# Second attention: the values' bias as a product of TensorE, their copy on ScalarE, the fourth unit of scores moved up

**Profiler page.** The page is one execution under the profiler, slowest core; times in us unless marked ns, Lnnn a source line. Parts: engine busy times, 40 slices in busy tenths (PEclk is TensorE's granted clock), DMA queues, the critical chain, the costliest instruction groups (busy, mean ns, idle before and its releaser), DMA issues. The chain is left out here.

```text
span 670.0 us, 11538 instructions
## 1 busy us (share of the span) xinstructions
PE 560.8 (84%) x3528; PEld 319.2 (48%) x3528; DVE 523.9 (78%) x1439; ACT 408.6 (61%) x1001; POOL 249.5 (37%) x277
## 2 busy tenths in 40 slices
PE   3899999999999988687897887788888878888783
PEld 2433344444344335444655554554545645545452
DVE  4678888888888657998698888788887787987503
ACT  2148977887887765564665666566656655646321
POOL 5665685464344320313313215124133232332130
PEclk9559999999999999799999999999998899999986
DMA  7100000000000000564746574564646546555720
GB/s 255 36 1 0 1 1 2 1 1 1 1 1 1 1 0 1 146 165 115 188 116 165 132 191 116 136 172 116 179 116 162 140 117 179 154 140 151 179 58 16
DMA packets 32782, 61.21 MB, mean 91 GB/s; under 512 B 9425, under 2 KB 15825, under 8 KB 32593
## 3 DMA queue, kind: packets, MB, share of 16 engines
q1 hardware_dynamic: 25808, 46.34, 25.8%
q10 hardware_dynamic: 6912, 14.14, 8.2%
HBM read 4.87 MB, written 1.05 MB: 9 GB/s over the span
## 5 line engine op out<-in xcount | busy, mean ns | idle before, releaser
L1366 ACT ACTIVATE probs<-ps,neg_max_b 128x128 f32<-128x128 f32 (+3 forms) x256 | 132.8, 525 | 119.9 <-DVE neg_max_b L1121 117.7
L1040 DVE TENSOR_REDUCE neg_max<-ps 128x1 f32<-128x512 f32 x256 | 162.7, 685 | 24.7 <-PE ps L693 22.0
L1302 ACT ACTIVATE probs<-ps 128x512 f32<-128x512 f32 x256 | 141.4, 614 | 35.8 <-PE ps L700 35.6
L1121 DVE CUSTOM_DVE_ANT_0 ps<-ps,causal_mask 128x128 f32<-128x128 f32 (+3 forms) x256 | 118.3, 504 | 47.3 <-PE ps L815 47.3
L1132 DVE STREAM_TRANSPOSE probs<-probs 128x128 f32<-128x128 f32 (+3 forms) x256 | 115.0, 488 | 0.8 <-ACT probs L1366 0.8
L815 PE MATMUL ps<-stack 64*128 64x128 f32 (+3 forms) x768 | 88.9, 350 | 22.0 <-ACT probs L1366 21.9
L815 PEld LDWEIGHTS ps<-stack 64*128 64x128 f32 x768 | 61.7, 191 | 65.5 <-ACT probs L1366 44.1
L693 PE MATMUL ps<-stack,q_stack 32*128 32x512 f32 x256 | 77.9, 524 | 9.4 <-DVE neg_max L1040 7.7
L700 PE MATMUL ps<-q_stack,stack 32*128 32x512 f32 x256 | 76.2, 501 | 1.2 <-DVE xn_lo L1076 1.2
L723 PE MATMUL ps<-probs,v_a 128*32 128x512 f32 x512 | 69.7, 616 | 4.4 <-ACT probs L1302 3.2
L693 PEld LDWEIGHTS ps<-stack,q_stack 32*128 32x128 f32 x256 | 29.5, 192 | 83.1 <-DVE neg_max L1040 62.5
(11 more groups left out here) (146 smaller groups left out, 944.2 us busy)
## 6 DMA issues: line engine op xcount, KB each, us to landing
probs<-probs SPq DMA_DIRECT2D x260, 104.0 KB, 2.5
q_stack<-probs SPq DMA_DIRECT2D x120, 104.0 KB, 2.5
probs<-probs ACTq DMA_DIRECT2D x92, 104.0 KB, 2.6
q_stack<-probs ACTq DMA_DIRECT2D x40, 104.0 KB, 2.6
v_b<-in_wb SPq DMA_DIRECT2D x1, 1536.0 KB, 7.9
x_res<-in_x SPq DMA_DIRECT2D x4, 256.0 KB, 3.8
out<-x_res SPq DMA_DIRECT2D x4, 256.0 KB, 3.3
bvb<-in_bvb SPq DMA_DIRECT2D x1, 512.0 KB, 6.9
```

Of the source, the lines that this page charges most:

```text
L1040: dve.tensor_reduce(c.neg_max[:, s % 2, j + a, qt:qt + 1], ps[:, n_bank(("N", s, i, a)), :], AX_X, ALU.max, negate=True).then_inc(c.n_free, 1)
L1121: dve.tensor_tensor_reduce(out=s, in0=s, in1=c.causal_mask[:, S - w:S], scale=-1.0, scalar=FLOAT_MAX, op0=ALU.add, op1=ALU.min, accum_out= ...
L1302: act.activation(probs(j + a, kt), ps[:, t_bank(("T", n, a)), :], ACT.Exp, scale=SCALE_A)\
L1366: act.activation(p_rows(i)[:, a, :], ps[:, 2 * (i % 2) + a, 0:w], ACT.Exp, scale=-1.0, bias=c.neg_max_b[:, h, i:i + 1], accum_out=c.sum_b[ ...
```

**Timings so far.**

| | us |
|---|---|
| median of 3 runs | 672.36 (670.07 to 673.5) |
| the profiled execution | 671.75 |
| its span | 670.0 |
| TensorE busy | 560.8 (84%) |
| VectorE busy | 523.9 (78%) |
| ScalarE busy | 408.6 (61%) |
| GpSimd busy | 249.5 (37%) |

**Reference program.**

```python
x = x + attn_a(layernorm(x))     # 16 heads of 8, softmax
x = x + ffn(layernorm(x))        # sigmoid(xr Wr) * (relu(xk Wk)^2 Wv)
x = x + attn_b(layernorm(x))     # 16 heads of 64, causal
x = x + ffn(layernorm(x))

def attn_b(y):
    QKV = y @ Wqkv_w.T + Wqkv_b
    scores = Q @ K.T / sqrt(64) + causal_mask
    m = max(scores);  z = exp(scores - m)
    S = z / (sum(z) + ghost[head])
    return (S @ V) merged over heads @ Wo_w.T + Wo_b
```

**Modification.**

- V's bias is added by TensorE: a first product of a constant (two rows of ones) with the bias split in two rows, accumulated with the three passes. ScalarE, not VectorE, copies the value tiles out of PSUM.
- The reciprocals are turned into bank 6, the bank of the product with V, after that was copied out, instead of bank 7. The last three still use bank 7.
- On TensorE the fourth unit's scores (`scores(n, 3)`) stand ahead of the output product and the turned reciprocals.
- The sums with the ghost term and their reciprocals (a power of -1) run on GpSimd.
- On ScalarE the copies of projected Q and K stand ahead of the first exponentials, and the copy of the product with V ahead of the third.
- The mixing layer's norm and the next batch's layer norm move to other steps, and the last steps are reordered.

```diff
+def split_value_bias(c, pool):
+    low = slice(HD_B, P)
+    pool.wait_ge(c.later_loaded, 8 * 16)
+    pool.tensor_copy(c.bias_rows[:], c.bvb[:]).then_inc(c.bias_high, 1)
+    pool.wait_ge(c.bias_high, 2)
+    pool.tensor_tensor(c.bias_rows[low, :], c.bvb[low, :], c.bias_rows[low, :].bitcast(F32), ALU.subtract)\
+        .then_inc(c.bias_ok, 1)
...
             def turn_reciprocals(n):
-                at = n + 3
-                p = at % PAIRS
+                if r_bank(n) == 6:
+                    pe.wait_ge(c.ob_sb, n + 1)
+                else:
+                    wait(pe, c.r_sb, n)
+                    pe.wait_ge(c.xt_ok, mix[6].k + 1)
                 pe.wait_ge(c.wide_ok, n + 1)
-                wait(pe, c.r_sb, n)
-                if at < ALL:
-                    if p in VALUE_STEPS:
-                        pe.wait_ge(c.vb_ok, values_before(at) + 2)
-                    if at + 1 < ALL:
-                        pe.wait_ge(c.qb_lo, at + 2)
                 for t in range(TILES):
-                    mm = pe.transpose(ps[:, 7, t * P:(t + 1) * P], c.a_tok[:, t, :], c.ident[:])
+                    mm = pe.transpose(ps[:, r_bank(n), t * P:(t + 1) * P], c.a_tok[:, t, :], c.ident[:])
...
             def times_values_b(n, kts):
-                    wait(pe, c.ob_sb, n)
+                    if n > 0 and r_bank(n - 1) == 6:
+                        pe.wait_ge(c.r_sb, n)
+                    else:
+                        wait(pe, c.ob_sb, n)
...
             def project_values_b(n, v):
-                three_passes(pe, ps[:, value_bank(v), :], (c.xn_hi[:, tok], c.xn_lo[:, tok]),
-                             (c.wb_hi[:, col:col + S], c.wb_lo[:, col:col + S])).then_inc(c.vb_ps, 1)
+                bank = ps[:, value_bank(v), :]
+                pe.matmul(bank, c.two_ones[:], c.bias_rows[:, half * S:(half + 1) * S], start=True, stop=False)
+                pe.matmul(bank, c.xn_hi[:, tok], c.wb_hi[:, col:col + S], start=False, stop=False)
+                pe.matmul(bank, c.xn_hi[:, tok], c.wb_lo[:, col:col + S], start=False, stop=False)
+                pe.matmul(bank, c.xn_lo[:, tok], c.wb_hi[:, col:col + S], start=False, stop=True)\
+                  .then_inc(c.vb_ps, 1)
...
             # TensorE, step_b
                 if p == 6:
+                    if b + 1 < B:
+                        pe.wait_ge(c.qb_lo, n + 2)
+                        ln_tensor(c, pe, 2, b + 1, 7)
                     m.receptance(pe, 5)
-                    if n >= 3:
-                        turn_reciprocals(n - 3)
                 if p == 7:
                     m.values(pe, 5)
+                    if b == B - 1:
+                        mix[6].turn_input(pe, 7)
+
+                scores(n, 3)
                 if n >= 4:
                     output_product_b(n - 4)
-                if p != 6 and n >= 3:
+                if n >= 3:
                     turn_reciprocals(n - 3)
-                if p == 6 and b + 1 < B:
-                    pe.wait_ge(c.r_sb, n - 2)
-                    ln_tensor(c, pe, 2, b + 1, 7)
-
-                scores(n, 3)
...
             # VectorE, step_b
                 if n >= 1:
                     turn_squares(n - 1, 3)
-                    reciprocals(n - 1)
...
                 turn_squares(n, 1)
-                if p in VALUE_STEPS:
-                    for v in (0, 1):
-                        keep_values_b(values_before(n) + v)
...
             # ScalarE, step_b
-                exponentials_b(n, 0)
                 if n + 1 < ALL:
                     high(n + 1, 0, c.qb_ps, c.qb_hi)
                     high(n + 1, 1, c.kb_ps, c.kb_hi, 5)
+                exponentials_b(n, 0)
                 exponentials_b(n, 1)
...
+                if n >= 3:
+                    keep_output_b(n - 3)
                 exponentials_b(n, 2)
                 if n >= 1:
                     exchange(act, n - 1, 3, (2, 3))
-                if n >= 3:
-                    keep_output_b(n - 3)
+                if p in VALUE_STEPS:
+                    for v in (0, 1):
+                        keep_values_b(values_before(n) + v)
...
             # GpSimd
             def widen_reciprocals(n):
+                heads = slice((2 * n) % HEADS, (2 * n) % HEADS + 2)
+                pool.wait_ge(c.s_exp, UNITS_OF_PAIR * (n + 1))
+                wait(pool, c.wide_ok, n)
+                pool.tensor_tensor(c.den_b[:], c.sum_b[:, heads, :],
+                                   c.ghost[:, heads].rearrange("p (a b) -> p a b", b=1)
+                                   .broadcast_to([P, 2, TILES]), ALU.add).then_inc(c.den_ok, 1)
+                pool.wait_ge(c.den_ok, n + 1)
+                pool.tensor_tensor(c.inv_b[:, n % 4, :, :], c.den_b[:],
+                                   c.minus_one[:].rearrange("p (a b) -> p a b", a=1).broadcast_to([P, 2, TILES]),
+                                   ALU.pow).then_inc(c.inv_ok, 1)
```

More of the change, by code:

```diff
@@ L92, in memory @@
     c.zero = c.sb("zero", [P, 1])
+    c.minus_one = c.sb("minus_one", [P, 1])
     c.ln_carry = c.sb("ln_carry", [P, 1])
@@ L111, in memory @@
     c.bvb = c.sb("bvb", [P, HEADS * HD_B])
+    c.bias_rows = c.sb("bias_rows", [P, HEADS * HD_B], F32R)
+    c.two_ones = c.sb("two_ones", [P, P], F32R)
     c.bob = c.sb("bob", [P, P])
@@ L176, in semaphores @@
     c.wide_ok, = c.sems("wide_ok")
+    c.bias_high, c.bias_ok = c.sems("bias_high", "bias_ok")
     c.squares_ok, c.even_in, c.odd_in = c.sems("squares_ok", "even_in", "odd_in")
@@ L221, in set_constants @@
     pool.memset(c.zero[:], 0.0).then_inc(c.set_const, 1)
+    pool.memset(c.a_chan[:, 0:P], 0.0).then_inc(c.set_const, 1)
+    pool.memset(c.minus_one[:], -1.0).then_inc(c.set_const, 1)
     pool.memset(c.xt[:, 0:1], 0.0).then_inc(c.set_const, 1)
@@ L224, in set_constants @@
     pool.memset(c.v_a[:], 0.0).then_inc(c.set_const, 1)
-    pool.wait_ge(c.set_const, 6)
+    pool.wait_ge(c.set_const, 8)
     pool.memset(c.v_a[:, :, :, :, HD_A:HD_A + 1], 1.0).then_inc(c.set_const, 1)
+    pool.wait_ge(c.set_const, 9)
+    pool.memset(c.a_chan[0:1, 0:P], 1.0).then_inc(c.set_const, 1)
+    pool.wait_ge(c.set_const, 10)
+    pool.memset(c.a_chan[HD_B:HD_B + 1, 0:P], 1.0).then_inc(c.set_const, 1)
+    pool.wait_ge(c.set_const, 11)
+    pool.tensor_copy(c.two_ones[:], c.a_chan[:, 0:P]).then_inc(c.bias_high, 1)
+def split_value_bias(c, pool):
[5 more added lines that the diff above has]
+        .then_inc(c.bias_ok, 1)
+    pool.wait_ge(c.bias_ok, 1)
 def split_weights(c, dve, hi, lo, w, n):
@@ L625, in values_for, with r_bank @@
         return 2 * TILES * b + (TILES if p < PAIRS // 2 else 2 * TILES)
+    def r_bank(n):
+        return 6 if n < ALL - 3 else 7
     def value_bank(v):
@@ L862, in project_values_b @@
                     pe.wait_ge(c.qb_lo, n + 2)
-                three_passes(pe, ps[:, value_bank(v), :], (c.xn_hi[:, tok], c.xn_lo[:, tok]),
-                             (c.wb_hi[:, col:col + S], c.wb_lo[:, col:col + S])).then_inc(c.vb_ps, 1)
+                if v == 0:
+                    pe.wait_ge(c.bias_ok, 1)
+                bank = ps[:, value_bank(v), :]
[4 more added lines that the diff above has]
+                  .then_inc(c.vb_ps, 1)
             def output_product_b(n):
@@ L885, in project_next @@
                 wait(pe, c.vb_ok, values_before(n))
-                wait(pe, c.r_sb, n - 3)
                 if p == PAIRS - 1:
@@ L1002, in _ @@
             pe.wait_ge(c.woa_loaded, 16)
-            pe.wait_ge(c.set_const, 7)
+            pe.wait_ge(c.set_const, 11)
             pe.wait_ge(c.ident_high, 1)
@@ L1010, in _ @@
                 step_b(n)
+            all_values(ALL - 3)
+            output_product_b(ALL - 4)
+            turn_reciprocals(ALL - 3)
             pe.wait_ge(c.s_exp, UNITS_OF_PAIR * ALL - 2)
[L1013 to L1016, removed]
             mix[6].keys(pe, 1)
@@ L1019, in _ @@
             all_values(ALL - 2)
+            turn_reciprocals(ALL - 2)
             output_product_b(ALL - 3)
-            turn_reciprocals(ALL - 2)
             mix[6].values(pe, 1)
             output_product_b(ALL - 2)
+            turn_reciprocals(ALL - 1)
             all_values(ALL - 1)
-            turn_reciprocals(ALL - 1)
             output_product_b(ALL - 1)
@@ L1133, in turn_squares, with divide_last @@
                        .then_inc(c.squares_ok, 1)
[L1135 to L1153, removed]
+            def divide_last():
+                n = ALL - 1
+                dve.wait_ge(c.ob_ps, n + 1)
+                dve.wait_ge(c.r_sb, n + 1)
+                dve.wait_ge(c.wob_ps, n - 1)
+                dve.tensor_tensor(out_at(n).rearrange("p (t g q) -> p t g q", t=TILES, g=QUADS),
+                                  ps[:, 6, :].rearrange("p (g t q) -> p t g q", g=QUADS, t=TILES),
+                                  inv_chan.rearrange("p (t g q) -> p t g q", t=TILES, g=QUADS), ALU.mult)\
+                   .then_inc(c.o_normal, 1)
             def add_output_b(b):
@@ L1188, in last_steps @@
```

(53 more changed lines are left out.)

**Forecast.** The order on TensorE, with no engine full, was taken to hold each step of the second attention. 29 steps with late products at 1.2 us each give 35 us, so 672 goes to 637 us, range 621 to 656.

**After the run.** The kernel now needs 7.4% less time.

| | before | after |
|---|---|---|
| median, us | 671.22 (4 runs) | 620.09 (618.38 to 627.3, 4 runs) |
| profiled execution; its span, us | 671.75; 670.0 | 621.6; 619.5 |
| TensorE busy, us | 560.8 (84%) | 562.5 (91%) |
| VectorE busy, us | 523.9 (78%) | 496.5 (80%) |
| ScalarE busy, us | 408.6 (61%) | 420.1 (68%) |

The ratio is 0.9264, 95% interval 0.9175 to 0.9353: the kernel became 51 us faster. From the first of the 32 to the last it is 360.4 us before (256.67 to 617.05) and 311.0 us after (257.43 to 568.43). So 49.4 of the spans' 50.5 us lie in the 31 steps between; the tail behind the last became 1.9 us shorter (52.95 to 51.07) and the part ahead of the first 0.8 us longer.

What follows compares the result with a forecast made beforehand.

Steps and rivals of the forecast that it cites:

- The knot: On TensorE, fourth scores wait behind the output product and reciprocals, held by VectorE's value copies; removal starts them 2.0 us earlier.
- A step takes about 12.6 us: Second attention: length of a step with value products, TensorE busy 10.64 us, VectorE 10.73, ScalarE 7.79, none full.
- TensorE's floor of 11.1 us: TensorE's work in a step with value products after the change, 0.5 us added, making TensorE the next limit.
- 0.5 us of added products: Two new bias products on TensorE in a step with value products, about 0.25 us each.
- The saving of 1.2 us a step: Part of the 2.0 us earlier start expected to remain per step, giving 11.4 us; 29 steps give 35 us.
- the 1.25 us of copies per value step: VectorE's value copies, which TensorE awaits before turning reciprocals in the copies' bank; the change takes them off VectorE.
- The feared loss: ScalarE's earlier copies delay exponentials; TensorE waits 0.6 us more per step than it saves: 691 us; slower 0.06.

**Why the prediction was right in kind and too small.**

The forecast was 637 us (621 to 656) against 672, and 620.09 us was measured, 51 us faster instead of 35. That is 0.9 us under the range's lower end, less than the runs differ among themselves (618.38 to 627.3).

**The main cause.** The 51 us came because TensorE stopped waiting in the second attention. A step there handles one pair of heads; a batch has eight, 0 to 7, and value tiles are projected in 0, 1, 2 and 4. Over the steps (360.4 us before, 311.0 after) TensorE's idle time fell from 63.1 to 10.5 us, while its busy time rose from 297.2 to 300.5 us. The forecast said that an order on TensorE held the steps, not any engine's load. That was right of most steps; step 4 is the exception, told below. The knot it named, the fourth unit's scores behind the output product and the reciprocals, is the largest single part: with these scores put back the kernel took 640.4 us, and TensorE's waits for exponentials, 9.0 us before and 0.9 after in 188 us of the steps, rose again to 9.5. With the scores moved up, the reciprocals in the bank of the product with V and the last steps reordered, and nothing else changed, it took 650.9 us. That makes 16 to 19 us of the 49 us of the steps, under half. The other half of the knot, that the reciprocals wait for VectorE's value copies in their bank, was 5.3 of the 32.2 us that TensorE waited in 188 us before; the change of bank was not tried by itself.

A part of the 49 us came with the clock: the mean granted clock over the steps was 0.96 before and 0.99 after, and three steps 5 that ran at 0.85 took 1.5 to 1.7 us more than the one at 1.00, about 5 us together. How much more it gave was not separated. It does not make up the scores' share: with the scores put back the clock was 1.00 in all steps and they took 16.0 us more than after the change, and with the scores moved up as nearly the only change it was 0.96, as before, and they took 19.1 us less.

**The step's length was misread.** "A step takes about 12.6 us" came from a window of that length, which held 72 products and 10.64 us of TensorE's work. In true bounds the steps were 8.3 to 15.7 us long before, 11.6 on average; of those with value tiles steps 0, 1, 2 and 4 took 12.6, 11.3, 11.3 and 14.9 us in the middle batches. So also TensorE's floor of 11.1 us was set too high: after the change steps 1 and 2 lasted 10.3 us there, with TensorE busy throughout.

The Trainium skill, page "Perfetto Trace Analysis", section "Identifying the Most-Contended Engine", says that the busy share of matmuls is a poor measure of the distance to TensorE's peak. This case agrees: busy time was no fixed amount of work. In step 2, 9.76 us of it before and 0.5 us of added products gave the 10.3 us measured. In step 1 the same sum gives 8.71 + 0.5 = 9.2 us, and 10.3 was measured, because the step's bounds took in 58 products before and 67 after. With the scores put back, TensorE was busy for 9.95 us in step 2, bias products included, and for 10 us less over all steps than after the change.

**The saving of 1.2 us a step was about right for the steps that it came from, and too even.** Steps 1 and 2 gained 1.03 us in the middle batches. The steps without value tiles were to gain about as much: they gave 13.4 us in 15, 0.9 each, but step 3 lost 0.5 and step 6 gained 2.6. What the forecast missed lies in steps 0 and 4, 29.4 us in eight, and in step 6, 10.5 us in four. There its sum lacked a term: it gave the moved norms no price at all. They were the second part: added to the moved scores they shortened the steps by another 16.2 us, and put back alone in the changed kernel they cost 7.4 us of the steps (632.8 us in all, 12.7 us more by medians). Step 6 shows it best. Before, its turned norm waited for the reciprocals to leave the bank they shared:

```profile
521.18 0.67 PE L320 MATMUL ps<-ident,xn 128*128 128x128 f32 x4 [2.76 <-ACT pre L1373]
...
522.51 0.69 DVE L1165 TENSOR_TENSOR xn_lo<-ps,xn_hi 128x512 fp32r<-128x512 f32 x1 [4.58 <-ACT xn_hi L1390]
```

These are the timeline's lines of before: TensorE stood 2.76 us, VectorE 4.58 us. After, the turned norm runs ahead of the output product and the reciprocals, with no idle time of TensorE in front of it, and VectorE waits 1.82 us:

```profile
483.22 0.66 PE L343 MATMUL ps<-ident,xn 128*128 128x128 f32 x4
486.93 0.69 DVE L1186 TENSOR_TENSOR xn_lo<-ps,xn_hi 128x512 fp32r<-128x512 f32 x1 [1.82 <-ACT xn_hi L1415]
```

**VectorE's relief was priced in the wrong place.** The forecast counted the 1.25 us of copies per value step as part of the knot. With the copies and the bias put back on VectorE the changed kernel took 618.8 us, no more than without; the bias products cost TensorE 8.0 us in 32 tiles, and TensorE was by then the limit. Relief pays mostly in step 4, where VectorE has most to do: with the moved scores and norms kept but copies, sums and ScalarE's order put back the kernel took 630.9 us, VectorE was busy for 14.06 of one such step's 14.20 us, and 11.4 of the 14.1 us then missing in the steps were in these. More than half of that is not the work itself, by an estimate from the durations: with the work back, VectorE's mixing inputs ran beside GpSimd, and took up to 1.86 us instead of 0.71. So the three parts are the scores' place, the norms' places and, in step 4, work taken from VectorE. Their prices depend on what else is in place: the norms were worth 16.2 us when added second and 7.4 when taken out of the whole.

**The feared loss did not come.** With ScalarE's copies of Q and K ahead of the first exponentials these do start later (in a step 2, 2.26 us behind its first maximum instead of 0.43), but TensorE's waits for exponentials fell from 9.0 us to 0.9 us in 188 us of the steps. ScalarE's old order in the changed kernel gave 624.1 us, not clear of the changed kernel's own runs. The forecast had the program's start and end move by a microsecond or two only, and so they did: the end gained 1.9 us and the start lost 0.8 us.

**What to carry to other kernels.**

In a hand-ordered program, look for work that others wait for and that stands behind work nobody is short of; move it up, and price the move in each kind of step by itself, cut at a real step boundary. Work out the next limit over a whole batch of true steps, and expect busy time to change with the order. When TensorE has become the limit, an addition given to it is no longer free: here the copies with their bias could as well have stayed on VectorE.

**What the runs showed of the hardware.**

- VectorE operations with two inputs from SBUF became slower beside GpSimd's operations on 128x512 elements. The mixing input that takes 0.71 us took 1.85 us with the fourth scores moved up as nearly the only change, where it started at 484.43 together with GpSimd's product of 1.30 us. Before the change an 8-column sum that takes 0.12 us had taken 0.86 us beside GpSimd's subtraction, at 487.30. GpSimd's product was stretched in its turn, to 1.86 us, where a mixing input had started 0.02 us ahead of it (467.64, with the copies back on VectorE). An operation with one input in PSUM kept its 0.69 us beside GpSimd (522.51 before). The mixing input beside GpSimd's power of -1 on 128x8 elements was not slowed either, with 0.74 us (583.32 after). The Trainium skill, page "GPSIMD Engine Reference", section "Specifications", says that GpSimd's way to SBUF is shared with VectorE and contended by VectorE instructions with two SBUF inputs; these rows agree, except the one beside the power.
- A power of -1 on GpSimd took 1.65 us for 128x8 elements, where VectorE's reciprocal had taken 0.20 us. In the steps TensorE does not wait for it; in the tail TensorE waited 2.88 us for the widened reciprocals behind it.
- In three of four batches before, the granted clock was 0.85 over step 5, which then took 11.2 to 11.4 us, against 9.7 us in the batch where it stayed at 1.00. In one of them two products of 128x512 took 2.05 us together, and take 1.12 us after the change, at the lower and the upper of the clock's two levels (1.2 and 2.4 GHz); TensorE had stood 1.47 and 1.20 us just before. After the change the clock was 1.00 in all four steps 5. By 1.5 to 1.7 us for each of three steps that is about 5 of the 49 us, an estimate. The clock fell elsewhere too: over step 1 of the first batch it was 0.68 before, over step 2 of the first batch 0.70 after. What makes the clock fall in three steps 5, and not in that of the second batch, was not tried.
